# Another interleaving of the stages' steps in a two-layer memory and expert kernel

### Which function is being tuned?

```python
k = _causal_dwconv(hidden @ Wk.T, ckw, ckb)          # and v, q
alpha, eta, theta = ...                              # decays and step, per token
for c0 in range(0, S, CHUNK):                        # 4 chunks of 128
    g = _grad_fn(W_state, k[:, sl], v[:, sl]) * GRAD_SCALE
    g = g * jnp.minimum(MAX_GRAD_NORM / gn, 1.0)
    (S_state, W_state), Wtraj = jax.lax.scan(step, (S_state, W_state), xs)
    h = jax.nn.silu(jnp.einsum('btd,btod->bto', q[:, sl], W1t))
    outs.append(jnp.einsum('bto,btpo->btp', h, W2t))
out = retrieved @ Wo.T
out = out * jax.lax.rsqrt(jnp.mean(out * out, -1, keepdims=True) + EPS) * norm_g
x = _layernorm(x + out * (hidden @ gW.T + gb))
chosen = jnp.argmax(jnp.einsum('bsh,eh->bse', x, gate_w), axis=-1)
x = _layernorm(x + x + expert_out[chosen])           # expert_out = x @ expert_w[e].T
```

### What does the change do?

The string ORDER is replaced by another with the same 981 steps, each as often as before. All stages' steps stand in another order among each other, from the first line to the last. Operations, buffers and declared waits are the same; which use of a ring buffer falls to which bank follows the new order. The first expert step stands at place 720 before and 727 after, the last epilogue step at 878 and 876, and 84 of the 180 expert steps stand ahead of it in both. The last epilogue (ef) starts at place 789 before and 808 after, the epilogue ed ends at 787 and 828. Shown are the first line and the last five that differ, and the last line, which is common.

```diff
@@ -1308,22 +1308,22 @@
 ORDER = (
-    "p0p0p0p0p0p1p0p0p0p0s0p1p1p1p0p1p1p1p0p1l0p1p1l0l0p3p1s0l0s0l0l0p1p2l0l0s1s1s0s0l0s1l1l0s0p2p2p2r0p2p2p2p2r0r0l1p2p2l1r0"
...
-    "rdw0leeaebpfleeaecpfeaecealeleseebrdleleebpesfseleebleebebebebrbrdpfebebeclfrdy0edpfy0lfsfy0y0y0lelfecedsfy0reedlfw0sfec"
-    "x0lfrereececlfecrex0x0eeedw0edsfsfx0lfx0eeedx0eclfx0y0eex0eeecx0eclfx0x0x0x0x0ecx0x0x0x0ecx0x0x0rfeex0x0x0edrfedx0rfx0ed"
-    "ededrfedededx0edx0efx0efx0x0x0x0eex0efefx0x0x0x0x0x0x0x0x0eex0x0x0x0x0x0efeem0x0x0x0x0x0eex0m0eex0x0x0efx0eex0m0m0x0x0ee"
-    "eex0x0efx0x0x0eex0x0x0m0efeex0x0efm0efefx0efefx0efx0m0x0x0x0x0x0x0x0z0x0z0x0efx0x0x0x0x0x0x0x0x0x0x0x0x0x0x0x0x0z0z0z0z0"
-    "z0x0z0x0x0x0x0x0x0x0x0x0x0x0x0x0x0x0x0x0x0x0x0x0x0x0x0x0x0x0x0x0x0x0x0x0x0x0x0x0x0x0x0x0x0x0x0x0x0x0x0x0x0x0x0x0x0x0x0x0"
+    "p0p0p0p0p0p0p1p0p0p0p2p3p1p1p1p1p0p1s0p1p1l0s0p1l0l0l0s0l0l0s0p1s0p0p1s1p1l0l0l0s1l1l0s0s1p2p2p2r0p2l1p2s1l1p2r0p2l1r0p2"
...
+    "ealerclerbeaebecrdpfleeceaebsepfrdselfecpfleleecebpflfleeblesfebebebebebseeblflerdeby0lfy0y0lfsfecresfedlfy0sfy0y0ecedlf"
+    "lfedsflfreecsfx0reedecx0x0ecececececrfececw0x0rew0edeerfrfx0x0eex0x0x0x0x0x0x0x0x0x0x0x0x0x0x0x0x0x0x0x0x0x0x0edeex0x0ee"
+    "x0x0x0x0rfx0edx0x0x0x0x0x0x0edx0x0edx0ededx0x0x0x0eex0y0efx0efx0x0x0x0ededx0x0eex0x0efedefx0x0m0edx0x0m0x0eeeex0x0efx0x0"
+    "x0eeeeeex0x0x0eex0x0efeex0eeeex0x0x0x0efx0m0m0m0m0x0efefefefefm0x0efx0efefx0x0x0x0x0x0x0z0x0z0x0x0x0x0x0x0x0x0x0z0x0x0z0"
+    "z0x0x0z0z0z0x0x0x0x0x0x0x0x0x0x0x0x0x0x0x0x0x0x0x0x0x0x0x0x0x0x0x0x0x0x0x0x0x0x0x0x0x0x0x0x0x0x0x0x0x0x0x0x0x0x0x0x0x0x0"
     "x0x0x0x0x0x0x0x0x0x0x0x0x0x0x0x0x0x0x0x0x0"
 )
```

More of the change, by code:

```diff
@@ L1310 @@
 ORDER = (
-    "p0p0p0p0p0p1p0p0p0p0s0p1p1p1p0p1p1p1p0p1l0p1p1l0l0p3p1s0l0s0l0l0p1p2l0l0s1s1s0s0l0s1l1l0s0p2p2p2r0p2p2p2p2r0r0l1p2p2l1r0"
-    "p2l1s1s1l1s0e0s1e0l1s2s1l1e0l1l1s2l2r0s2s2e0l1p3p3p3p3p3e0p3p3p3p3p3r1l2r0e0r1l2s2l2p4s3r1e0l2s2e0p3l2p5s3p4s3p4p4l2e0l2"
-    "l2e0p4l2p4p4p4r1p4l3s2r2p4p4e0l3s3l3e0s3e1p6l3e1r1e0l3s4s3r2s4l3r2l3s4e1l3l3l4e1p5s3p5s4p5s4e0p5p5l3p5p5r1r2s4l4l4p5p5p5"
-    "l4r3e2r2p5e1l4r3e2l4s5s5l4l4s5e1r3p6e2p6p6l4e2p6r3p6l4p6p6e0l5p7e1s4s5p6p6l5e1r4l5l5e2s6r3e1l5r2r4e1l5l5e3s5r4p7e2s6s6p7"
@@ L1315 @@
[L1315 to L1318, removed]
@@ L1319 @@
-    "r7sasae8r9e6lasbpce8pclapcsalar9pcpcpcpclbsae7pce7pdsbr8lbe7e8lblae6sae7e6pce7sbr9rae7lbr9e8pflbscrasce9e9sce8rae7sbsclb"
-    "pdpcsbpdlbpde9pdralbpdpde9pde8pdlblce8lbpdpde7sblclce7pee8rblce8rar9pde9lclceae8scsdldlcrbsde9e8sdpeeaeapepelce8rbpelcsd"
-    "scpesdpepee9rbealde8e9e8ldrcldsde9e9eapepelde9ebldebrbealde9selde9pfrcpfebebeasepfldseeae9e9rceapfeaebpfeapfpfrcseraecec"
-    "rdw0leeaebpfleeaecpfeaecealeleseebrdleleebpesfseleebleebebebebrbrdpfebebeclfrdy0edpfy0lfsfy0y0y0lelfecedsfy0reedlfw0sfec"
@@ new lines @@
+    "l1r0s0p2s1s2s2l1l1l1e0p3p3p3s2p3s1l1l1p3p3p3p2s1p3p4r1p3e0p3s2l2s2l2l2l2r0p3r1l2s3s3l2p6p4p4p4l2r1l2e0l2p4p4p4p4l3l2p5s3"
+    "r0e0s2r1e0p4l3s3e1l3l3p4r1s3r2e0l3e1l3p4e1s2e1p5p5p5r2l3p5r2p5p5p5e0p5e0l3l3l3r2e0l4e0p5p5l4e2s3p5e0l4s4r1e1r3l4e1e0r2l4"
+    "e2s4l4e0s4p6l4s3p6s4s5l4p6p8e2l4s4p6l5r3p7p6p6r3p6l4e1p6e2e1e1e0s4e0l5p6p6e1l5s5r2l5e2s4r3r4e3s5l5l5pae3e1s5r3s5p7l5e2e3"
+    "e1l5p7e1p7l5p7p7l5p7l6p7e3e2r4p7e1e2e2e2r4s5e1p7p7e3s6l6s6r4l6e2s5l6e4e2e4r4l6p7l6l6l6e2s6s6r3r5e3l6e4p8p8p8s6e2p8l6p9p8"
@@ new lines @@
+    "p8p8e4e3r4s6l7p8r5e2pbr5p8e3l7s7s7l7e3l7e3e3r6e4s7r5l7e5l7e3l7e5l7r5p8s6e4s7l7e3p9p9e5p9s7p9p9l7l8p9e5r6p9e4r6p9e4e3e4e4"
+    "s7p9p9e3r6l8e5s8r7l8s7r6r5l8e6p9s8e6l8e4s8l8pae4l8l8e4e5s9s8pal8e6l9l8r7pae6s8e4r7e4papapapae5s8l9pae5papar7r6l9s9e5l9e5"
+    "e6e5e5l9l9e7r7s8l9s9s9e7l9sae6r8l9e7e5pbpbpbl9s9s9e5pdpbpbpbe7pblae6pbr8e5r8pce6lapbe6pbr7lalar8lapblae6sae7r9lae6e8s9sa"
+    "e8e6r8e7pclapcsalae6e8pcsasae6pcpcpcpclbe7r8pclae8r9r9e7e6pcsbe7e7lbralbsbr9lbe9lbe8e8lbsbe7sbsbr9salbe7e9pdpdpdralbsce9"
@@ new lines @@
+    "ralbe9pde7pdpdpdpde8rae8lbpclcpesbpde7e8pde7e8lclce9rbsceae8lcralcpdr9lce8scpfscsce9pee8pelceasbearbpescrbe8pepepeeasdpe"
+    "e9pee9lclclde8pee9lde9lde9rcrbe9easdldrasdseebsdrbldpeebrcldeae9sdseldrcldpfpfebsepflde9sdebe9pfeapfrdleeaeapfpfw0eaeaea"
+    "ealerclerbeaebecrdpfleeceaebsepfrdselfecpfleleecebpflfleeblesfebebebebebseeblflerdeby0lfy0y0lfsfecresfedlfy0sfy0y0ecedlf"
+    "lfedsflfreecsfx0reedecx0x0ecececececrfececw0x0rew0edeerfrfx0x0eex0x0x0x0x0x0x0x0x0x0x0x0x0x0x0x0x0x0x0x0x0x0x0edeex0x0ee"
```

### What does the profiler show before the change?

How to read it: one execution, slowest core, us unless ns; L and a number is a source line. 1 busy time by engine, 2 the same in 40 slices (tenths; PEclk the granted TensorE clock), 3 DMA queues, 4 the chain that set the end, 5 groups by cost and what they waited for, 6 DMA issues and landing times.

```text
span 543.2 us, 11149 instructions
## 1 busy us (share of the span) xinstructions
PE 447.7 (82%) x3502; PEld 339.5 (62%) x3502; DVE 379.5 (70%) x1123; ACT 309.3 (57%) x779; POOL 325.4 (60%) x451
## 2 busy tenths in 40 slices
PE   4589797998988899888899899896488679678990
PEld 2355665777756577666778586665366567466780
DVE  3456877879869788786969779687767447536561
ACT  1254465566476648456673776455538577535662
POOL 2004345283684967768585846666715777767777
PEclk9797999999999999999899899988769789978996
DMA  8512344344545273544535354548354647547631
GB/s 219 159 58 82 118 71 125 112 82 129 114 138 145 82 187 81 166 110 132 132 99 155 89 164 92 159 116 236 118 138 98 176 144 211 163 172 218 211 128 60
DMA packets 61354, 73.21 MB, mean 135 GB/s; under 512 B 17293, under 2 KB 48206, under 8 KB 61296
## 3 DMA queue, kind: packets, MB, share of 16 engines
q1 hardware_dynamic: 50624, 46.12, 30.2%
q0 software_dynamic: 8848, 25.44, 17.5%
q10 hardware_dynamic: 1824, 0.93, 0.7%
HBM read 44.19 MB, written 19.22 MB: 117 GB/s over the span
## 4 chain that ended last, share of the span: by engine, by line
PE 29%; DVE 26%; POOL 13%; ACT 12%; issue 9%; DMA 9%; SPq 1%; ACTq 0%; POOLq 0%; DVEq 0%
DVE kq_in L559 9%; PE bank L518 6%; POOL sorted_rows L1033 4%; ACT rows L966 4%; PE bank L1248 4%; DMA y<-in_hidden 3%; PE bank L536 3%; POOL out L1287 3%; PE bank L605 3%; ACT os L1282 2%; DMA out<-os,xs_token 2%; PE bank L920 2%; DVE gt L609 2%; POOL rstd L958 2%; DVE grad_w L815 2%
## 5 line engine op out<-in xcount | busy, mean ns | idle before, releaser
L1033 POOL DMA_INDIRECT sorted_rows<-rows,index x64 | 69.2, 1081 | 30.0 <-issue 14.2
L1287 POOL DMA_INDIRECT out<-os,xs_token x71 | 70.2, 988 | 21.7 <-issue 13.2
L559 DVE SCALAR_TENSOR_TENSOR kq_in<-shared,conv_w,kq_in 128x256 f32<-128x256 f32 x144 | 70.3, 544 | 9.0 <-ACT kq_in L553 8.8
L518 PE MATMUL bank<-front 128*64 128x256 f32 x512 | 62.6, 400 | 7.4 <-DMA bias_t<-in_bias_t 7.4
L605 PE MATMUL bank<-front 128*128 128x256 f32 x256 | 63.8, 399 | 4.8 <-DVE bias_g L324 4.8
L1248 PE MATMUL bank<-shared,front 128*128 x212 | 55.9, 411 | 5.9 <-ACT rs L1267 3.0
L605 PEld LDWEIGHTS bank<-front 128*128 128x128 f32 x256 | 49.0, 199 | 12.9 <-issue 6.6
L518 PEld LDWEIGHTS bank<-front 128*64 128x64 f32 x512 | 37.0, 144 | 27.9 <-DMA bias_t<-in_bias_t 7.4
L1248 PEld LDWEIGHTS bank<-shared,front 128*128 128x128 f32 x212 | 41.5, 206 | 13.6 <-issue 8.3
L937 DVE SCALAR_TENSOR_TENSOR y<-bank,rms,gt 128x256 f32<-128x256 f32 x64 | 26.5, 476 | 26.1 <-POOL rms L933 16.6
L966 ACT ACTIVATE rows<-y,rstd 128x256 f32<-128x256 f32 x64 | 33.1, 588 | 19.3 <-POOL rstd L960 16.8
(11 more groups left out here) (212 smaller groups left out, 1191.7 us busy)
## 6 DMA issues: line engine op xcount, KB each, us to landing
front<-sorted_rows SPq DMA_DIRECT2D x71, 130.0 KB, 2.9
front<-in_hidden_t SPq DMA_DIRECT2D x16, 512.0 KB, 5.2
decay<-gate_clear SPq DMA_DIRECT2D x16, 512.0 KB, 4.0
y<-in_hidden POOLq DMA_DIRECT2D x16, 512.0 KB, 5.4
q<-kq_in SPq DMA_DIRECT2D x64, 64.0 KB, 2.1
carry<-carry_rows SPq DMA_DIRECT2D x32, 128.0 KB, 2.8
hq<-hq SPq DMA_DIRECT2D x64, 64.0 KB
shared<-in_w_expert SPq DMA_DIRECT2D x2, 1024.0 KB, 7.6
```

Source lines behind the costliest of these rows:

```text
L518: ins = pe.matmul(halves[half(side), kind, :, :], w[:, k, kind * D:(kind + 1) * D], pairs[:, k, side, :, :], start=k == 0, stop=k == KH - 1)
L559: dve.scalar_tensor_tensor(dst, raw[g][:, kind, :, tap:tap + P], conv_w[:, kind, tap:tap + 1], dst, ALU.mult, ALU.add))
L1033: pool.indirect_dma_start(sorted_rows[:, :], bass.IndirectOffsetOnAxis(index[i2][:, b:b + 1], 0), R[:, b, :], None, bounds_check=NE * REGI ...
L1287: pool.indirect_dma_start(out[:, :], bass.IndirectOffsetOnAxis(xs_token[t % LOADS][:, i:i + 1], 0), os_[o][:, i, :], None, bounds_check=TO ...
```

### What were the times without the change?

| what | before |
|---|---|
| median of 3 runs | 544.12 us (543.85 to 545.38) |
| the profiled execution, its own time | 544.46 us |
| its span | 543.2 us |
| mean granted TensorE clock | 0.932 |
| TensorE busy | 447.7 us (82%) |
| VectorE busy | 379.5 us (70%) |
| GpSimd busy | 325.4 us (60%) |
| ScalarE busy | 309.3 us (57%) |

### What was predicted before the run?

With the same work, only idle time of the in-order engines could change, with TensorE setting the pace through the middle. The sum was 544.1 - 4.5 + 0.6 = 540 us, with a range from 529 to 552 us.

### What happened to the run time?

Run time went up by 0.97%.

The kernel became slower: 550.22 us as the median of 14 runs (547.0 to 554.16) against 544.21 us of the kernel before in the same rounds (541.68 to 548.81). The ratio is 1.0097, with a 95% interval from 1.0065 to 1.013. The ratio is taken over the fast runs of both kernels and so differs a little from the quotient of the two medians.

The account below looks back on a forecast made before the run.

Parts of the forecast that it names:

- The reordered early units give or take about 1 us: First units, in their new order: a change of about 1 us either way, entered in the sum as +0.6 us.
- About half of the 9 us of the loose stretch comes back, 4.5 us: From 360 to 400 us, between last projections and expert tiles: half of TensorE's 9 us extra idle time is saved.
- The tail should stay: After the last epilogue: 96 expert steps left in both orders, 52 of the last 67 us fixed by GpSimd's output scatters.
- The way to the other side: Last epilogue's scatter held up some 7 us by expert instructions queued ahead, ending at 551 us; slower overall had chance 0.35.

### Why was the prediction wrong?

The prediction was 540 us with a range to 552, faster than before; measured were 550.22 us, 0.97% slower. The range held the time, the direction was wrong.

**Main cause.** The first steps of the new order, up to 130 us, bring the results of two learn steps late against the rest of TensorE's work. The first step stands behind products and convolution taps of the next unit, which it preceded in the old order; the second result comes 1.5 us later after the next unit's projections than in the old order, while TensorE has 2.5 us less work ahead of it. TensorE waits 1.77 and 3.19 us for them, and within 1.5 us of the end of each wait its granted clock falls to half, for 13.7 and for 3.4 us. With a third stretch, behind another wait, that makes 20.5 us at half clock between 60 and 130 us, where the old kernel kept the full clock. The kernel is 11.8 us late by the projections of unit 5. With the first 122 steps of the old order put back and all else as in the new one, the kernel took 537.52 us, a ratio of 0.9787. With the new order kept and the three largest gaps of 76 to 112 us filled by repeated products, it took 537.55 us, a ratio of 0.9851, though the first product that waits for a learn result started no earlier. With the two learn steps and a state update moved forward instead, it took 543.22 us, a ratio of 0.9934.

**"The reordered early units give or take about 1 us": this is the step that failed.** It rested on TensorE being busy for 35.80 of 40 us in a stretch of the middle, where an order can save little. That says nothing of what an order can lose, and it was read from 320 to 360 us, not from the first units, where two late results left TensorE idle and then at half clock. New early steps with the old late ones took 559.04 us, 2.2% more than the old kernel, so the term that was put at +0.6 us was some +12 us.

**"About half of the 9 us of the loose stretch comes back, 4.5 us": right in kind, too small.** From 360 to 400 us TensorE is busy for 34.72 us in place of 26.88, and no transfer for an epilogue's residual stands among the longer pieces of the new chain there. Old early steps with the new late ones took 539.55 us, 1.4% less than the old kernel, about 7.5 us. The gain was real, and the early loss was larger: -1.4% and +2.2% make +0.8%, and +0.97% was measured.

**"The tail should stay": wrong by 4 us.** The output scatters from the end of pair 15's to the end of pair 34's took 52.8 us in place of 48.6, with a hole behind the last table, which came later. Whether these 4 us can be had by themselves stays open: with the last table moved forward the hole closed (48.8 us), but the last epilogue ended later, and the kernel took 555.91 us, a ratio of 1.016, not clear of the new kernel's 1.0097. The prediction also took a row at 475.96 us for the last scatter of sorted rows; the last one ended at 489.7 us.

**The way to the other side was named, but at the wrong place.** It was to be expert steps ahead of the last epilogue's, which hold it up by 7 us, with an end at 551 us and no change of the tail. That 551 lies near the measured 550.22 is luck. The last scatter of sorted rows ended at 490.6 us against 489.7: the late part had caught up nearly all that the early part lost, and it was the tail that then lost 4 us.

**A rival that fell.** VectorE's conv taps last 614 ns in the mean in the new kernel and 544 in the old, 10 us more busy time, because more of them overlap with instructions on GpSimd (70 of 144 in place of 56). With the gaps filled they still last 599 ns, and that kernel is faster than the old one, so the time does not hang on their sum. One slow tap counts all the same: of the nine ahead of the second late learn result, one lasted 1785 ns, some 1.3 us of the wait of 3.19.

The Trainium skill, "TensorE: Matmul & The Clock Gate", section "HAM oscillation — how this bites in real kernels", reckons the cost of a low clock as the time at it, times one minus the ratio of the two clocks. By that the 20.5 us cost 10.2 us, an estimate, and 17.1 of them 8.5 us. The traces agree in size: where filled gaps took away these 17.1 us, 7.9 us were given back.

### What carries over to other kernels?

When only an order changes, look at the first units as closely as at the loose end: a late result there left TensorE idle, and most of the loss reached the end. When a result is late, look at each of its operands and at each engine on its way: the queue that it stands in may be only one of several things that hold it. Read the granted clock of each stretch beside the busy time, because at half clock an engine looks busy while it does less: count instructions in the window as well. Where a short gap of TensorE is followed by a stretch at half clock, put a step there that is ready, or move the awaited step forward on all its engines; even repeated products, with no use of their own, were worth 2.4% here, part of it from later stretches.

### What was unexpected of the hardware?

Gaps of 1.14 and 1.77 us, with TensorE busy for 4.3 us in between, were followed by 13.7 us at half clock, in three traces with these first steps at the same place of the order. With the two filled down to 0.27 and 0.87 us the clock stayed full. The length of a gap alone doesn't tell: the old kernel has one of 2.06 us, and its clock stayed full.

```profile
84.49 0.72 PE L686 MATMUL bank<-kq_in 64*128 64x128 f32 x8 [2.06 <-DVE gt L609]
```

In the trace with the filled gaps three later stretches of 3.4 us, at 185.4, 253.6 and 284.4 us in the new kernel, were gone too, though the steps there are the same. They were also gone with three steps moved, where one of 6.8 us stands at 133.5 us. Why stays open.

A conv tap of 475 ns on VectorE lasted up to 3834 ns in the new kernel, while two wide elementwise operations ran on GpSimd one after the other. The 74 taps with no GpSimd instruction beside them lasted at most 486 ns.
